# Three-tile turns in a recommendation tower: look-ups one tile further ahead, rows written first in a turn, bank copy behind all high parts

## What was changed

The look-ups run one tile further ahead: in turn t GpSimd finishes tile t+5 (it was t+4) and begins t+6 (it was t+5), and all ten of tile 4 now stand before the low parts of round -1. SyncE writes the rows of tile t+4 at the beginning of turn t and not behind the three loads of `x0_spread`. ScalarE's copy into the bank follows the high part of 1c and no longer precedes it. TensorE takes 1e, 1b, 1s where it took 1s, 1e, 1b. The amount of work stays the same.

```diff
--- before.py
+++ after.py
@@ -79,7 +79,7 @@
 HIGHS = ["2b", "2d", "2s", "2e", "0a", "1b", "1s", "1d", "1c"]
 OWN_LOWS = ["2s", "2e", "0a", "1s", "1c"]
 POOL_LOWS = ["2b", "2d", "1b", "1d"]
-TAKEN = ["2c", "2b", "2a", "2s", "2d", "2e", "0b", "0a", "1s", "1e", "1b", "1d", "1a", "1c"]
+TAKEN = ["2c", "2b", "2a", "2s", "2d", "2e", "0b", "0a", "1e", "1b", "1s", "1d", "1a", "1c"]
 RING = 4
 
 PARTS = {"0a": 0, "1c": 0, "2b": 1, "2e": 1, "1b": 1, "2d": 2, "1d": 2}
@@ -354,28 +354,30 @@
             low_parts(-2, "1b")
             low_parts(-2, "1d")
             rows_free(4, 0)
-            gather(4, 0, 0, EARLY)
+            gather(4, 0, 0, SLOTS)
             low_parts(-1, "1b")
             low_parts(-1, "1d")
+            rows_free(5, 1)
+            gather(5, 1, 0, EARLY)
 
             def turn(t, half, look_up=2):
 
                 low_parts(t, "2b")
                 low_parts(t, "2d")
                 if look_up > 0:
-                    gather(t + 4, half, EARLY, SLOTS)
+                    gather(t + 5, 1 - half, EARLY, SLOTS)
                 if there(t + 2):
                     low_parts(t, "1b")
                     low_parts(t, "1d")
                 if look_up > 1:
-                    rows_free(t + 5, 1 - half)
-                    gather(t + 5, 1 - half, 0, EARLY)
+                    rows_free(t + 6, half)
+                    gather(t + 6, half, 0, EARLY)
 
             with pool.Fori(0, WHOLE - 4, 2) as t:
                 for half in range(2):
                     turn(t + half, half)
-            turn(TILES - 6, 0)
-            turn(TILES - 5, 1, look_up=1)
+            turn(TILES - 6, 0, look_up=1)
+            turn(TILES - 5, 1, look_up=0)
             turn(TILES - 4, 0, look_up=0)
 
             pool.wait_ge(prod_ready, count(FORMED, WHOLE - 1, "0b"))
@@ -480,10 +482,11 @@
             reload_rotations(-1, 1)
 
             def turn(t, half, more=True):
+                if there(t + 4):
+                    write_x0(t + 4, half, more)
                 for letter in "qrp":
                     reload_spread(t, letter, half)
                 if there(t + 4):
-                    write_x0(t + 4, half, more)
                     reload_rotations(t, half)
 
             with sp.Fori(0, WHOLE - 4, 2) as t:
@@ -947,12 +950,12 @@
                     high_parts(t, "1d")
                 if two and finish:
                     outputs2(t)
+                if one:
+                    high_parts(t, "1c")
                 if there(t + 4):
 
                     act.wait_ge(own_lo_ready, count(OWN_LOWS, t, "1s"))
                     copy_rep(t + 4)
-                if one:
-                    high_parts(t, "1c")
 
             high_parts(-3, "0a")
```

## The program it belongs to

```python
e = jnp.stack([tbl_0[ids[:, 0]], ..., tbl_38[ids[:, 38]]], axis=1)      # (1024, 39, 16)
x0 = xk = e
for idx, (W, b) in enumerate(params):                                   # three layers of 128 outputs
    z = jnp.einsum('bhd,bkd,hks->bsd', x0, xk, W) + b[None, :, None]
    z = jax.nn.relu(z)
    if idx != n_layers - 1:
        half = z.shape[1] // 2
        xk = z[:, :half, :]
        direct.append(z[:, half:, :])
    else:
        direct.append(z)
z = jnp.sum(jnp.concatenate(direct, axis=1), axis=-1)
h = jnp.concatenate([z.reshape(z.shape[0], -1), dense_ctx], axis=1)
h = jnp.maximum(h @ W_top1 + b_top1, 0.0)
h = jnp.maximum(h @ W_top2 + b_top2, 0.0)
y = h @ W_top3
```

## The kernel as it stood

| | before |
|---|---|
| time, median of 3 runs | 1312.25 us (1309.18 to 1314.74) |
| profiled execution, its own time | 1313.71 us |
| its span | 1311.9 us |
| TensorE (PE) busy | 1198.6 us, 91% |
| VectorE (DVE) busy | 1129.5 us, 86% |
| GpSimd (POOL) busy | 982.2 us, 75% |
| ScalarE (ACT) busy | 816.3 us, 62% |
| chain that ended last, largest shares | POOL 63%, issue 20%, PE 10% |

### One profiled run, no edit

The page is one execution under the profiler, slowest core; times in us unless marked ns, Lnnn a source line. Parts: engine busy times, 40 slices in busy tenths (PEclk is TensorE's granted clock), DMA queues, the critical chain, the costliest instruction groups (busy, mean ns, idle before and its releaser), DMA issues.

```text
span 1311.9 us, 14520 instructions
## 1 busy us (share of the span) xinstructions
PE 1198.6 (91%) x3982; PEld 748.1 (57%) x3982; DVE 1129.5 (86%) x702; ACT 816.3 (62%) x904; POOL 982.2 (75%) x457
## 2 busy tenths in 40 slices
PE   3588999999999999999999999999999999999889
PEld 1255655555555555565555556655565656566556
DVE  2469989899889988999888899988888989999873
ACT  1337656667666666666656667666666676666564
POOL 6626878988888878888887888888879878875430
PEclk9879999999999999999999999999999999999899
DMA  7964555556665565566555655665565566652200
GB/s 184 225 160 104 123 117 132 137 111 136 150 140 118 118 146 121 115 146 150 128 118 125 143 114 131 146 148 117 120 137 128 113 142 150 145 124 62 49 7 1
DMA packets 65550, 163.23 MB, mean 124 GB/s; under 512 B 20865, under 2 KB 38305, under 8 KB 53250
## 3 DMA queue, kind: packets, MB, share of 16 engines
q1 hardware_dynamic: 55298, 160.45, 52.5%
q0 software_dynamic: 10240, 2.64, 2.2%
HBM read 158.67 MB, written 4.20 MB: 124 GB/s over the span
## 4 chain that ended last, share of the span: by engine, by line
POOL 63%; issue 20%; PE 10%; ACT 2%; DMA 2%; DVE 1%; SPq 0%; POOLq 0%; DVEq 0%; ACTq 0%
POOL parts_lo L318 36%; POOL gathered L328 28%; PE ps L735 4%; PE ps L739 2%; PE ps L740 1%; PE ps L741 1%; ACT parts_hi L828 1%; DMA gathered<-table,rows_sb 1%; DVE prod L538 1%; DMA x_rows<-gathered 1%; ACT ps L825 1%; DMA x_rep<-x_rows 0%; PE ps L791 0%; PE ps L793 0%; PE ps L792 0%
## 5 line engine op out<-in xcount | busy, mean ns | idle before, releaser
L538 DVE TENSOR_TENSOR prod<-x_spread,ps 128x2048 f32<-128x2048 f32 (+1 forms) x384 | 720.7, 1926 | 19.2 <-POOL parts_lo L318 8.8
L318 POOL TENSOR_TENSOR parts_lo<-prod,parts_hi 128x2048 fp32r<-128x2048 f32 x128 | 584.4, 4589 | 193.9 <-ACT parts_hi L828 193.4
L828 ACT ACTIVATE parts_hi<-prod 128x2048 fp32r<-128x2048 f32 (+1 forms) x224 | 397.3, 1786 | 291.6 <-DVE prod L538 255.1
L735 PE MATMUL ps<-prod,w_sb 128*128 128x512 f32 x1216 | 556.2, 599 | 9.4 <-ACT ps L825 4.8
L328 POOL DMA_INDIRECT gathered<-table,rows_sb x320 | 395.0, 1234 | 98.0 <-issue 86.3
L739 PE MATMUL ps<-parts_lo,w_hi 128*128 128x512 f32 x832 | 365.9, 440 | 47.2 <-POOL parts_lo L318 47.1
L735 PEld LDWEIGHTS ps<-prod,w_sb 128*128 128x128 f32 x1216 | 233.1, 192 | 243.5 <-issue 219.6
L740 PE MATMUL ps<-parts_hi,w_lo 128*128 128x512 f32 x832 | 325.9, 392 | 0.0
L741 PE MATMUL ps<-parts_hi,w_hi 128*128 128x512 f32 x832 | 325.7, 391 | 0.0
L545 DVE TENSOR_TENSOR parts_lo<-prod,parts_hi 128x1536 fp32r<-128x1536 f32 (+1 forms) x96 | 188.1, 1984 | 101.4 <-ACT parts_hi L828 101.4
L825 ACT ACTIVATE ps<-ps,b_sb 32x512 f32<-32x512 f32 (+1 forms) x384 | 247.2, 644 | 26.1 <-PE ps L741 15.5
(11 more groups left out here) (57 smaller groups left out, 194.3 us busy)
## 6 DMA issues: line engine op xcount, KB each, us to landing
x_spread<-x_rows SPq DMA_DIRECT2D x256, 256.0 KB, 5.3
x_rot<-x_rows SPq DMA_DIRECT2D x32, 768.0 KB, 7.9
x_rot<-x_rows SPq DMA_DIRECT2D x32, 576.0 KB, 5.1
x_spread<-x_rows SPq DMA_DIRECT2D x128, 128.0 KB, 5.4
x_rot<-x_rows SPq DMA_DIRECT2D x32, 256.0 KB, 8.4
x_rep<-x_rows SPq DMA_DIRECT2D x32, 192.0 KB, 2.8
x_rot<-x_rows SPq DMA_DIRECT2D x32, 192.0 KB, 5.2
gathered<-table,rows_sb POOLq DMA_INDIRECT x320
```

The costliest lines, as they stand in the source:

```text
L318: nc.gpsimd.tensor_tensor(parts_lo[:, i, 0:n, :], prod[:, slot(t, unit), 0:n, :], parts_hi[:, i, 0:n, :].bitcast(F32), ALU.subtract).then_ ...
L538: last = nc.vector.tensor_tensor(prod[:, slot(t, unit), c:c + m, :], left(c, m), right(c, m), ALU.mult)
L735: mm = nc.tensor.matmul(out_ps, w_native[:, c - native_first, :], prod[:, slot(t, unit), c - first, :], start=begin, stop=finish)
L828: return nc.scalar.activation(dst, src, ACT.Copy)
```

## Measured

Faster: a run takes 2.7% less time than it did.

The changed kernel takes 1276.45 us (median of 4 runs, 1274.65 to 1277.18) beside 1310.72 us for the kernel before in the same comparison: a ratio of 0.9734, with a 95% interval of 0.9705 to 0.9764. That is 34 us less. The forecast was 1265 us, with a range of 1243 to 1288 us.

A forecast was written before the change was run, and what follows sets the result against it. The prediction took TensorE as the limit at 35.7 us a turn, 36.2 with remaining waits, against 37.8: 30 x 1.6 = 48 us less, some 3 us given back at the start. It named 1265 us, 8 times in 10 between 1243 and 1288.

The forecast's parts named there:

- The two remedies: Copy moved from in front of 1c's high part, rows written early: together they remove VectorE's wait of 3.2 us a turn.
- VectorE's turn: In the loop, without the wait before 1c's low part, VectorE's turn falls from 37.8 to 34.6 us.
- what waits stay: Half a microsecond a turn allowed on top of TensorE's 35.7 us, giving 36.2 us a turn.
- the way to a slower kernel: VectorE's and GpSimd's low parts slow each other by 3.2 us, look-ups delay 10 us: about 1322 us; slower by over 0.5%: 0.05.
- TensorE's limit: In the loop, TensorE without its waits needs 37.8 - 2.1 = 35.7 us a turn and becomes the limit.
- TensorE's order: Taking 1e before 1b and 1s fills part of TensorE's waits of 2.1 us a turn; no size of its own.
- Start and turns: Fuller look-up before the loop gives back say 3 us; some 30 turns at 1.6 us each give 48 us less.

## Looking back

### Why the prediction was right, and which term it mis-sized

- **The main cause.** The kernel became faster because VectorE lost a wait of about 3.2 us in each turn. It had waited for ScalarE's high part of the unit 1c, which stood behind a bank copy that waited for rows from memory (53.6 us of VectorE's idle time in 620 us before, none after). With only the high part of 1c moved ahead of that copy in the kernel before, the time was already 1277.8 us beside 1313.95; the whole change took 1276.45 beside 1310.72.
- **The two remedies overlap.** The prediction took the copy's move and the early rows together. Each alone removes the wait: with the copy put back ahead of 1c, but the rows early, the kernel took 1277.51 us beside 1313.95 us. Their gains do not add.
- **The mis-sized term: VectorE's turn.** The prediction said that it falls to 37.8 - 3.2 = 34.6 us and that TensorE becomes the limit, at 36.2 us with what waits stay. The turn fell to 36.4 us and VectorE set it (busy 616.29 of 620 us). That 36.2 came so near to 36.4 is luck: the limit that it stood for was not the one that held. The low part of 1c, brought forward, met GpSimd's subtraction of 1d and took 4.17 us in place of 2.29: 1.88 of the 3.2 us were given back, and 37.8 - 3.2 + 1.88 = 36.5 us is the turn that was measured within 0.1 us. The prediction named this meeting, but only as the way to a slower kernel, with both engines slowed by 3.2 us; it belonged into the likeliest case, at 1.88 us, and GpSimd was not slowed (4608 ns beside 4589). Moving VectorE's subtraction in the changed kernel behind the next turn's first product, away from GpSimd's, brought it back to 2284 ns and the kernel to 1245.5 us.
- **The number was in the trace of before.** The prediction said that the two subtractions had never met before. Ahead of the loop they had, in the timeline of the kernel before:

```profile
61.90 9.01 POOL L318 TENSOR_TENSOR parts_lo<-prod,parts_hi 128x2048 fp32r<-128x2048 f32 x2
...
68.71 4.36 DVE L545 TENSOR_TENSOR parts_lo<-prod,parts_hi 128x2048 fp32r<-128x2048 f32 x1
```

  GpSimd ended at 70.91 us and VectorE at 73.07, 2.16 us later. Put into the plan of the new turn, with GpSimd's pair ending after VectorE is ready, this would have given the delay.
- **TensorE's limit.** The prediction put it at 35.7 us by taking TensorE's own waits from the turn. With VectorE's subtraction moved away from GpSimd's, a turn took 35.3 us with TensorE busy 619.98 of 620 us. The estimate was 0.4 us high and, in the changed kernel, was not what ended the turn.
- **TensorE's order.** The prediction let the new order (1e ahead of 1b and 1s) fill part of TensorE's waits. With the old order put back alone in the changed kernel the time was 1277.86 us, a ratio of 0.9721 to the kernel before, where the whole change has 0.9734: no difference that shows. That step missed, and it cost the forecast little, since it had no term of its own.
- **Start and turns.** The prediction allowed 3 us lost to the ten early look-ups and a gain in 30 turns. The first product of turn 0 began at 110.79 us, and at 111.57 us before, so nothing was lost. Between the first products of turn 0 and of turn 28 lie 1054.6 us before and 1018.7 us after, 36 us less, or 1.28 us in each of 28 turns where 1.6 in each of 30 had been forecast. The sum came out at 48 - 3 = 45 us, and 34 us were measured. From 1312.25 us it gives 1267 us, where the prediction named 1265 us.

### What to carry to other kernels

When a wait is taken from one engine, plan where its work lands in the new turn and what runs beside it there: here a subtraction of two SBUF operands on VectorE, begun while GpSimd was in such a subtraction, stood still until that one had ended. Look for the same pair already overlapping somewhere in the old trace, the start of the kernel too, and take the price from that row. And where a change holds two remedies for one wait, try each alone: the simpler one, here two lines exchanged on ScalarE, may give all of the gain.

### What the runs showed of the hardware

GpSimd's look-ups are longer, too, when VectorE's subtraction runs beside them: the first one behind GpSimd's low parts took 2.83 us at 655.18 us in the changed kernel, and the next 0.95 us. It ended at 658.01 us, 0.83 us after VectorE's low part of 1c (657.18). The change did not bring this with it. In the kernel before, the look-up beside VectorE's low part of 1c, which ran from 675.08 to 677.37 us, was as long and ended 0.82 us after it:

```profile
675.15 3.04 POOL L328 DMA_INDIRECT gathered<-table,rows_sb  x1 [0.30 <-issue]
```

When the subtraction was moved one product later, the long one moved with it, in the timeline of that kernel:

```profile
673.59 0.96 POOL L328 DMA_INDIRECT gathered<-table,rows_sb  x1 [0.16 <-issue]
674.85 2.42 POOL L328 DMA_INDIRECT gathered<-table,rows_sb  x1 [0.30 <-issue]
```

```profile
674.18 2.29 DVE L548 TENSOR_TENSOR parts_lo<-prod,parts_hi 128x2048 fp32r<-128x2048 f32 x1
```

The look-up at 673.59 had ended before the long one began, and the long one ended at 677.27, 0.80 us after VectorE at 676.47. The Trainium skill, "SBUF — State Buffer", section "Who interferes with whom", infers that a `tensor_tensor` leaves the writing of descriptors alone, since it holds only the read interface; the look-ups of these kernels, taken as a whole, were not left alone, with 2.42 and 2.83 us beside 0.95, and the measurement decides. What in the look-up waits was not taken apart.
